# Linear attention with a gated FFN: the output banks in PSUM beside the states, the scores made a pair of heads ahead

### What does this kernel compute?

```python
x = L0_attn_X                                  # (16, 512, 128)
xn = layernorm(x)
q, k, v = heads(xn @ Wq.T), heads(xn @ Wk.T), heads(xn @ Wv.T)
qn = max over the tokens of norm(q), kn = max over the tokens of norm(k)   # one of each per head
q, k = q / qn, k / kn
kv = cumsum(k[..., :, None] * v[..., None, :], axis=2)
num = cumsum(v, axis=2) + einsum('bhnd,bhnde->bhne', q, kv)
den = arange(1, n + 1) + einsum('bhnd,bhnd->bhn', q, cumsum(k, axis=2))
s = (num / den[..., None]) @ Wo.T + bo
g = silu((silu(xn @ wg.T) * (xn @ wu.T)) @ wd.T)
return x + s * g
```

### Which lines change?

Outputs get two banks of their own, `b_o`. The states, which had the bank `b_t`, go into the columns of the first output bank that the outputs leave free, so `states(u)` now waits for `o_ready`. `b_t` and `b_x` are gone: values use the bank of the first head's scores (`b_v`), FFN products that of the second (`b_f`), each after the weights have been read from it. The running sums and the turned result use `b_n` and `b_y`. `scores(u + 1)` are made in step `u`, ahead of the products of its outputs, and the first head's weights of `u + 1` are made, copied and split at the end of step `u`. The orders of TensorE, ScalarE, VectorE and GpSimd within a step are rewritten to fit; the arithmetic stays.

```diff
@@ -186,24 +186,29 @@
         b_q = pb("b_q")
         b_k = pb("b_k")
         b_n = pb("b_n")
-        b_t = pb("b_t")
-        b_x = pb("b_x")
+        b_o_both = ctx.enter_context(nc.psum_tensor("b_o", [P, 2, 512], F32))
         b_y = pb("b_y")
         def o_bank(h):
-            return b_s_both[:, h, 0:C * VE].rearrange("p (c e) -> p c e", c=C)
+            return b_o_both[:, h, 0:C * VE].rearrange("p (c e) -> p c e", c=C)
         def q_bank(n):
-            return b_s_both[:, 0] if n == 1 else b_q[:, :]
+            return b_o_both[:, 0] if n == 1 else b_q[:, :]
         def k_bank(n):
-            return b_s_both[:, 1] if n == 1 else b_k[:, :]
-
-        first_banks = (b_x[:, :], b_y[:, :], b_x[:, :], b_y[:, :])
+            return b_o_both[:, 1] if n == 1 else b_k[:, :]
+
+        b_v = b_s_both[:, 0]
+        b_f = b_s_both[:, 1]
+        first_banks = (b_s_both[:, 0], b_s_both[:, 1], b_s_both[:, 0], b_s_both[:, 1])
+
+        def sums_bank(b):
+            return b_n if b else b_y
+
         norms_ps_view = b_n[:, 0:N // 2]
         spread_ps = b_n[:, 256:260]
         norm_max_ps = b_n[:, 262:263]
-        st_ps = b_t[:, 0:3 * VE].rearrange("p (c e) -> p c e", c=3)
+        st_ps = b_o_both[:, 0, 512 - 3 * VE:512].rearrange("p (c e) -> p c e", c=3)
         wv_in = sem("wv_in")
         wq_in = sem("wq_in")
@@ -548,21 +553,21 @@
             def body(b, first, last):
                 for t in range(NP):
                     u = b * NP + t
-                    if t in (3, 5, 7):
-                        hidden_lo(b, (t - 3) // 2)
-                    if not (first and t == 0):
-                        outputs_lo(u - 1)
                     split_weights(u, 0)
-                    if u + 2 < PAIRS:
-                        invert_norms(u + 2)
-                        split_weights(u, 1)
                     if t == 0 and not last:
                         ln_rstd_of(b + 1)
                     if t == 0 and not first:
                         scale_gate(b - 1)
+                    split_weights(u, 1)
+                    if u + 2 < PAIRS:
+                        invert_norms(u + 2)
                     if t == 1 and not last:
                         rows_lo(b + 1)
-                    if first and t == 1:
+                    if t in (2, 4, 6):
+                        hidden_lo(b, t // 2 - 1)
+                    if not (first and t == 0):
+                        outputs_lo(u - 1)
+                    if first and t == 0:
                         pool.wait_ge(wo_hi_ready, 1)
                         pool.tensor_tensor(wo_p[1][:, :, :], wo_t[:, :, :], wo_p[0][:, :, :],
                                            ALU.subtract).then_inc(wo_lo_ready, 1)
...
@@ -655,8 +659,6 @@
             def scores(u):
                 pe.wait_ge(q_lo_ready, u + 1 if some(u) else 2)
                 pe.wait_ge(k_lo_ready, u + 1 if some(u) else 2)
-                if some(u):
-                    pe.wait_ge(o_ready, u)
                 for c in range(C):
                     cols = slice(c * P, (c + 1) * P)
                     for p, (k_part, q_part) in enumerate(((k_hi, q_hi), (k_hi, q_lo), (k_lo, q_hi))):
@@ -668,7 +670,7 @@
                                 mm.then_inc(scores_ps, 1)
             def sums_before(u):
-                pe.wait_ge(weights_ready, 2 * u + 2)
+                pe.wait_ge(state_lo_ready, u + 1)
                 for c in range(1, C):
                     for h in range(2):
                         rows = slice(h * DH, (h + 1) * DH)
@@ -676,8 +678,6 @@
                                   start=(c == 1), stop=False, skip_group_check=True)
             def attend_before(u):
-                pe.wait_ge(state_hi_ready, u + 1)
-                pe.wait_ge(state_lo_ready, u + 1)
                 for c in range(1, C):
                     cols = slice(c * P, (c + 1) * P)
                     for q_part, s_part in ((q_hi, state_hi), (q_hi, state_lo), (q_lo, state_hi)):
...
@@ -821,72 +825,77 @@
                     half, pair = t // 4, t % 4
                     more = n < PAIRS
+                    pe.wait_ge(weights_ready, 2 * u + 1)
+                    if first and t == 0:
+                        v_weights(2)
+                    if t < 4:
+                        values(b, 1, t, b_v)
+                    elif not last:
+                        if t == 4:
+                            x_turned(b + 1)
+                        values(b + 1, 0, t - 4, b_v)
+
                     if more:
                         project_qk(n)
                     if first and t == 0:
-                        pe.wait_ge(v_lo_ready, C)
-                    scores(u)
+                        scale_of_columns()
+                        pe.wait_ge(col_step, 1)
+                        sum_values(0, 1)
+
+                    pe.wait_ge(weights_ready, 2 * u + 2)
+                    if first and t == 1:
+                        ffn_weights(3)
                     if t in (1, 3, 5):
-                        pe.wait_ge(silu_h_ready, NF * b + (t + 1) // 2)
+                        ffn_gate(b, t // 2)
                     if t in (2, 4, 6):
-                        pe.wait_ge(hidden_ready, NF * b + t // 2)
-                    if t == 0 and not first:
-                        pe.wait_ge(gate_ready, b)
-                    if more:
-                        norms(n)
+                        ffn_up(b, t // 2 - 1)
+                    if t == 7:
+                        ffn_down(b)
+
                     if t == 3 and not first:
                         pe.wait_ge(out_ready, b)
                     if t == 4 and not last:
                         pe.wait_ge(xc_lo_ready, b + 2)
-                    if t in (0, 1) and first:
-                        pe.wait_ge(vs_lo_ready, t + 1)
                     if t in (5, 7) and not last:
                         pe.wait_ge(vs_lo_ready, 2 * b + (t + 1) // 2)
+                    if more:
+                        norms(n)
+                    if some(u):
+                        pe.wait_ge(o_ready, u)
                     states(u, half, pair, NP * b + (4 if t < 4 else 8))
-                    if t < 5 or not last:
-                        pe.wait_ge(v_lo_ready, NP * b + 4 + t)
-                    if first and t == 0:
-                        v_weights(2)
-                    if t < 4:
-                        values(b, 1, t, b_x[:, :])
-                    elif not last:
-                        if t == 4:
-                            x_turned(b + 1)
-                        values(b + 1, 0, t - 4, b_x[:, :])
-
-                    if more:
-                        spread_norms(n)
                     if first and t == 2:
                         pe.wait_ge(wo_hi_ready, 1)
                         pe.wait_ge(wo_lo_ready, 1)
                     if not (first and t < 2):
                         project_out(u - 2)
-
+                    if more:
+                        spread_norms(n)
+
+                    if u + 1 < PAIRS:
+                        if t < 4 or not last:
+                            pe.wait_ge(v_lo_ready, NP * b + 5 + t)
+                        if t in (1, 3, 5):
+                            pe.wait_ge(silu_h_ready, NF * b + (t + 1) // 2)
+                        if t in (2, 4, 6):
+                            pe.wait_ge(hidden_ready, NF * b + t // 2)
+                        if t == 7:
+                            pe.wait_ge(gate_ready, b + 1)
+                        scores(u + 1)
+
+                    if t == 0 and first:
+                        pe.wait_ge(vs_lo_ready, 2)
                     sums_before(u)
                     attend_before(u)
-                    if t == 0 and first:
-                        sum_values(0, 1)
+                    attend_own(u, 0, half, pair)
+                    if more:
+                        pe.wait_ge(norm_sq_ready, n + 1)
                     if t == 2 and not first:
                         turn_mixed(b - 1)
                     if t == 3 and not last:
                         sum_xn(b + 1)
                     if t in (4, 6) and not last:
                         sum_values(b + 1, t // 2 - 2)
-
-                    attend_own(u, 0, half, pair)
-                    if first and t == 0:
-                        scale_of_columns()
-                    if more:
-                        pe.wait_ge(norm_sq_ready, n + 1)
-                    if first and t == 0:
-                        ffn_weights(3)
-                    if t in (0, 2, 4):
-                        ffn_gate(b, t // 2)
-                    if t in (1, 3, 5):
-                        ffn_up(b, t // 2)
-                    if t == 7:
-                        ffn_down(b)
                     attend_own(u, 1, half, pair)
             batches(body)
@@ -938,7 +947,7 @@
             def copy_weights(u, h):
                 act.wait_ge(weights_ready, 2 * u + h + 1)
                 if some(u):
-                    act.wait_ge(o_ps, 2 * u)
+                    act.wait_ge(o_ps, 2 * u - 1 + h)
```

(155 more changed lines are left out.)

1 line of the change is left out of this document (removed).

### What did one profiled run look like?

How to read it: one execution, slowest core, us unless ns; L and a number is a source line. 1 busy time by engine, 2 the same in 40 slices (tenths; PEclk the granted TensorE clock), 3 DMA queues, 4 the chain that set the end, 5 groups by cost and what they waited for, 6 DMA issues and landing times.

```text
span 1002.4 us, 38487 instructions
## 1 busy us (share of the span) xinstructions
PE 948.9 (95%) x15063; PEld 569.7 (57%) x15063; DVE 832.0 (83%) x1951; ACT 736.5 (73%) x1348; POOL 638.1 (64%) x666
## 2 busy tenths in 40 slices
PE   4889999999999999999999999999999999999996
PEld 1456555655565555556655555555555555655553
DVE  6788888888888888888888888888888888888785
ACT  5577777777877777777867777777777777777772
POOL 6476666666665665766666666665756666666563
PEclk9799999999999999999999999999999999999999
DMA  4143453545435353443635335353353535344342
GB/s 139 31 79 65 72 100 61 106 61 88 86 68 102 63 105 65 74 97 65 106 62 103 69 69 101 63 103 65 76 95 68 102 63 105 67 72 90 61 87 47
DMA packets 288820, 80.20 MB, mean 80 GB/s; under 512 B 262016, under 2 KB 288256, under 8 KB 288640
## 3 DMA queue, kind: packets, MB, share of 16 engines
q1 hardware_dynamic: 288640, 77.73, 41.0%
HBM read 11.08 MB, written 4.19 MB: 15 GB/s over the span
## 4 chain that ended last, share of the span: by engine, by line
POOL 54%; issue 34%; PE 6%; DVE 3%; ACT 1%; POOLq 1%; DMA 0%; ACTq 0%; DVEq 0%
POOL w_lo L452 26%; POOL o_lo L458 12%; POOL norm_inv L445 6%; POOL hid_lo L463 6%; POOL ln_rstd L439 2%; POOL gate_up L478 2%; POOL xs_lo L471 1%; PE b_s L665 1%; PE b_n L632 1%; PE b_t L648 1%; PE b_s L693 1%; ACT w_hi L942 1%; POOLq L451 0%; ACT q_hi L922 0%; DMA x_in<-X 0%
## 5 line engine op out<-in xcount | busy, mean ns | idle before, releaser
L458 POOL TENSOR_TENSOR o_lo<-o,o_hi 128x512 f16<-128x512 f32 x127 | 147.5, 1161 | 286.2 <-ACT o_hi L955 286.2
L452 POOL TENSOR_TENSOR w_lo<-weights,w_hi 128x512 f16<-128x512 f32 x254 | 294.2, 1158 | 14.6 <-ACT w_hi L942 7.5
L1154 DVE SCALAR_TENSOR_TENSOR weights<-b_s,causal 128x512 f32<-128x512 f32 x256 | 176.5, 690 | 51.8 <-PE b_s L665 51.5
L942 ACT ACTIVATE w_hi<-weights 128x512 f16<-128x512 f32 x256 | 162.6, 635 | 52.5 <-DVE weights L1154 52.5
L910 ACT ACTIVATE q_sq<-b_q 128x512 f32<-128x512 f32 x127 | 75.8, 597 | 113.4 <-PE b_q L581 113.4
L693 PE MATMUL b_s<-v_hi,w_hi 128*128 128x66 f16 x1024 | 120.4, 194 | 10.4 <-POOL w_lo L452 4.3
L693 PEld LDWEIGHTS b_s<-v_hi,w_hi 128*128 128x128 f16 x1024 | 93.1, 97 | 56.4 <-POOL w_lo L452 36.7
L693 PE MATMUL b_s<-v_lo,w_hi 128*128 128x66 f16 x1024 | 119.3, 193 | 0.0
L693 PE MATMUL b_s<-v_hi,w_lo 128*128 128x66 f16 x1024 | 118.4, 193 | 0.0
L1199 DVE SCALAR_TENSOR_TENSOR k_lo<-b_k,norm_inv,k_hi 128x512 f16<-128x512 f32 x127 | 94.7, 746 | 12.2 <-ACT k_hi L929 1.4
L648 PEld LDWEIGHTS b_t<-v_hi,k_tok 128*64 128x64 f16 x1536 | 72.5, 109 | 52.1 <-issue 51.9
(11 more groups left out here) (250 smaller groups left out, 2888.5 us busy)
## 6 DMA issues: line engine op xcount, KB each, us to landing
x_in<-X SPq DMA_DIRECT2D x16, 256.0 KB, 3.8
x_res<-X SPq DMA_DIRECT2D x16, 256.0 KB, 3.2
out<-out_sb SPq DMA_DIRECT2D x16, 256.0 KB, 2.8
k_tok<-k_hi SPq DMA_TRANSPOSE x128, 2.3
k_tok<-k_lo SPq DMA_TRANSPOSE x128, 2.4
oT_hi<-o_hi SPq DMA_TRANSPOSE x127, 2.5
oT_lo<-o_lo SPq DMA_TRANSPOSE x127, 2.5
wv<-WvT SPq DMA_DIRECT2D x1, 512.0 KB, 3.9
```

The lines of the kernel that those rows point to most:

```text
L452: pool.tensor_tensor(w_lo[:, h], weights[:, h], w_hi[:, h], ALU.subtract).then_inc(w_lo_ready[h], 1)
L458: pool.tensor_tensor(o_lo[:, u % 2], o[:, u % 2], o_hi[:, u % 2], ALU.subtract)\
L942: act.activation(w_hi[:, h], weights[:, h], ACT.Copy).then_inc(w_hi_ready[h], 1)
L1154: dve.scalar_tensor_tensor(out=weights[:, h], in0=b_s_both[:, h].rearrange("p (c q) -> p c q", c=C), scalar=W_SCALE, in1=causal_all, op0=A ...
```

### How long did it take before?

| | |
|---|---|
| time, median of 3 runs | 1004.73 us (1004.49 to 1004.74) |
| profiled execution: time, span | 1004.08 us, 1002.4 us |
| TensorE busy | 948.9 us (95%) |
| VectorE busy | 832.0 us (83%) |
| ScalarE busy | 736.5 us (73%) |
| GpSimd busy | 638.1 us (64%) |
| mean granted TensorE clock | 0.992 |

### What did the forecast say?

The prediction took a loop of waits, not a full engine, to set the pace: 7.1 us against 7.46 us a pair, 0.36 us times 128 pairs, 46 us saved, giving 958 us, 80% between 915 and 1003 us.

### Faster or slower?

Change in run time: +4.0%.

The changed kernel takes 1044.24 us (median of 4 runs, 1041.08 to 1045.5) against 1004.61 us beside it: a ratio of 1.0396 (95%: 1.0367 to 1.0425), so 4% slower.

What follows compares the result with a forecast made beforehand.

Steps and rivals of the forecast that it cites:

- the sum: Per pair of heads: 7.1 us against 7.46 us, so 0.36 us times 128 pairs, 46 us saved.
- the start as it was: The kernel's start: the prediction left it unchanged in its count.
- The mechanism named for the gain: Scores made one pair ahead, first head's weights ready before the pair: 2.07 us from reciprocal to weights leaves the loop.
- the loop from outputs to scores: A pair's outputs share two banks with the next pair's scores; this loop of waits takes 7.32 us a turn.
- no engine is full: Where the change acts, a loop of waits was said to set the pace, not any engine's work.
- VectorE's waits: Of 67 pairs in 500 us: 32.6 us for the outputs, 25.6 us for the scores, 0.87 us a pair.
- the new loop of a usual step: Keys' scaling and low part, normalisation, second weights, FFN product, norms, inverse norm: estimated 7.0 to 7.1 us, counted as 7.1.
- The other loop that the prediction saw: On VectorE, keys' scaling (687 ns) and low part (746 ns) before normalisation; through FFN bank and norms back to the keys.
- The way to the slower side: ScalarE's queue, queries' scaling behind squares, weights and SiLU, stretches the new loop to 7.6 us: about 1022 us; slower 0.17.

### Why was the prediction wrong?

It said 958 us, faster, 80% between 915 and 1003 us; the kernel went from 1004.6 to 1044.2 us. A sequence has eight steps, one for each pair of heads, counted here from 0; their lengths are means of the traces.

**The main cause of the 4% is what the sum left out: work that had lain in waits.** The sum had one term, 0.36 us saved in each of 128 steps, and set the work that is done once or a few times a sequence, in its new places, at nothing. In the kernel before, VectorE applied the LayerNorm (once a sequence, 1.35 us) in its wait for the scores, GpSimd made the rows' low part in its wait for the outputs' high part, and TensorE did not wait for the transposed outputs. The change took the waits away or moved this work, so that it now stands ahead of operations that others wait for. Three such places are shown, the first two by times:
- GpSimd makes the low part of the normalised input rows (once a sequence) before the low part of the attention's outputs. The transpose of the latter opens a row of seven in SyncE's queue, and TensorE waited up to 1.5 us a sequence for the last. With the outputs' low part ahead of the rows' (and of the FFN's hidden low part) and nothing else changed, the ratio to the kernel before fell from 1.0396 to 1.0257, and step 3 from 8.30 to 7.46 us.
- VectorE applies the LayerNorm ahead of the norms by which the keys are scaled. With three of its four chunks left out the ratio fell from 1.0396 to 1.0312, and step 1 from 7.85 to 7.04 us. Leaving out the same chunks in the kernel before changed nothing (1.0002, 0.9991 to 1.0013), so this cost belongs to the change.
- GpSimd makes the LayerNorm's power and the gate's scaling ahead of the inverse norm in step 0. With them put behind it step 0 fell by 0.33 us, but GpSimd's low parts then ran beside the apply, which took 2.47 instead of 1.98 us, and step 1 grew; only with the apply cut did the sequence gain. This place is shown by the step lengths, not by the time alone.

The first two together (the apply cut and not moved) gave 1.0137: 2.6 of the 4 points. With the third as well the ratio was 1.0107, and a sequence took 60.03 us, against 59.77 us before and 62.20 us in the changed kernel. What is left of the spans is mostly a longer start (3.0 us in the changed kernel) and a longer end (4.3 us: TensorE waits there for transposes, and its granted clock in the last 13 us is 0.55). The prediction left the start as it was and did not count the end; no run was aimed at either.

**The mechanism named for the gain was there, the gain was not.** The scores did leave the loop from outputs to scores: VectorE's wait for the outputs vanished. The prediction said that no engine is full and priced VectorE's waits as slack of the whole kernel, 46 us. But the page before has TensorE at 95%: it was busy 58.6 of 60 us in the middle of that kernel, 0.17 us idle in a step of about 7.5 us; if its busy time per step stays, 128 steps hold 22 us and no more. Its busy time is not its floor (with the second head's weights moved ahead of the normalisation one step of eight came down to 6.73 us), but that took other waits away too, and the steps beside it grew. The sum also set the new loop of a usual step, 7.1 us, against the old average of all steps, 7.46 us, which holds step 7 with its 8.30 us; the other seven took 7.35 us on average, so even with 7.1 us come true it would have been 0.25 us in seven steps of eight, 28 us. In the changed kernel steps 2, 4 and 6 gained 0.10 to 0.19 us, and step 5 lost 0.29 us.

**The other loop that the prediction saw was there, but not at its price.** It named the chain from the keys' high and low parts through normalisation, second weights, FFN bank and norms back to the keys, and put the usual step at 7.0 to 7.1 us, an estimate without its terms, so no term of it can be checked alone. (It placed the keys' scaling on VectorE; ScalarE makes it.) That chain is now waited on: in 500 us of the middle ScalarE waited 81.0 us for the inverse norm, where it had waited 1.9 us. Steps 2, 4, 5 and 6 came out at 7.14 to 7.54 us, while the average step was 7.77 us (62.20 / 8), since steps 0, 1, 3 and 7 were longer. With the second weights taken ahead of the normalisation, which makes this loop shorter, TensorE's loads waited 3.7 instead of 31.3 us for the weights, and the time fell by only about 5 us (ratio 1.0349): the wait moved to the norms. So the loop is not what made the kernel 4% slower. What sets steps 5 and 7, 0.3 us longer each, stays open.

**The way to the slower side was misnamed.** It was to be ScalarE's queue, in every step, with 1022 us. ScalarE was itself waiting, and what made the kernel slower was GpSimd's and VectorE's order, in a few steps of each sequence.

### What carries over to other kernels?

Before a wait is taken away, look for what lies in it: work that is free in the old order because an engine waits there anyway must find another free place, and what finds none is seen by reading the steps one by one (0, 1 and 3 of eight here), not the average step. A gain from removing a wait on one engine is bounded by the idle time of the engine that is nearly full, as long as that engine's own busy time stays; here that row, TensorE's 58.6 of 60 us, said 22 us where 46 us were forecast. And a usual step is compared with a usual step, not with an average that holds a long one. An operation's place in an engine's order is judged by the deadline at the end of its chain: operations of 1.2 to 1.3 us on GpSimd, put ahead of another, cost about 14 us (1.4 points) through a queue of transposes.

### What did the runs show of the hardware?

Two kinds of VectorE instruction that read and write only SBUF took much longer beside GpSimd's low parts. A chunk of the LayerNorm's apply took 390 ns on average in the kernel before, 543 ns in the changed one and 649 ns in the kernel where GpSimd makes the inverse norm and the outputs' low part first and its low parts run through most of the apply. The median chunk took 0.33 to 0.34 us in all three: single chunks were held, the longest for 1.22 us. In that last kernel a sum of 128x4 elements, 0.16 us elsewhere, took 1.12 us; VectorE's timeline, then GpSimd's:

```profile
538.05 1.12 DVE L1127 TENSOR_TENSOR ln_var<-ln_dev,ln_gap 128x4 f32<-128x4 f32 x1
```

```profile
537.99 1.16 POOL L457 TENSOR_TENSOR w_lo<-weights,w_hi 128x512 f16<-128x512 f32 x1 [1.55 <-ACT w_hi L951]
```

It started 0.06 us after GpSimd's low part and ended with it (539.17 and 539.15). In one sequence GpSimd's low part came a little earlier against VectorE's order (289.80): there the operation two places ahead of the sum, which started at 289.84, took 1.14 us, and the sum, behind GpSimd's end, 0.16 us. So it is the meeting that costs, not the instruction.

The Trainium skill, "SBUF — State Buffer", section "Who interferes with whom", says that VectorE and GpSimd share a pair of SBUF ports as an exclusive lock, and that a VectorE instruction with two SBUF inputs contends with a GpSimd instruction that reads SBUF. The sum has two SBUF inputs, and the trace agrees: it lasted until GpSimd's instruction ended.

So a reordering on GpSimd alone changed VectorE's durations: the order that mended the transposes and the inverse norm made the step that holds the apply 0.5 us longer.
